# Expert stage of an audio tower: gathers issued ahead of scatters, two scatters in flight, 71 blocks

## The edit

In GpSimd's stream the gather of block b + 4 now comes ahead of the scatter of block b; it waits on its own for `wsel_done`, since VectorE reads the two weights out of the gather's buffer. Scatters alternate between two semaphores. A scatter waits for the one two before it, and for the one just before it only where that belongs to another expert: VectorE computes the count to wait for into `others`, and GpSimd loads it into a register. Padding alternates between two sets of 128 rows. TensorE keeps the expert's number from the up product for the down product one iteration later, and loads it again only at the start of each turn of the loop. There are 71 blocks.

```diff
-NBLOCK = 2 * T // P + NE
+NBLOCK = 2 * T // P + NE - 1
+TAIL = (NBLOCK - 1) // 4 * 4
...
+        same, others = rb("same", [1, NBLOCK]), sb("others", [1, NBLOCK], U32)
-        idx_out = [sb(f"idx_out{i}", [P, 1], U32) for i in range(2)]
+        idx_out = [sb(f"idx_out{i}", [P, 1], U32) for i in range(4)]
...
             def gather(b, slot):
+                if not isinstance(b, int) or b > 3:
+                    pool.wait_ge(wsel_done, b - 3)
+                    pool.sem_inc(pool_held, 1)
                 pool.tensor_copy(idx_in[slot][:], index[:, 0, bass.ds(b, 1)]).then_inc(idx_in_done, 1)
...
-            def scatter(b, par):
-                pool.tensor_copy(idx_out[par][:], index[:, 1, bass.ds(b, 1)]).then_inc(idx_out_done, 1)
+            def scatter(b, slot, rolled, more):
+                par = slot % 2
+                pool.tensor_copy(idx_out[slot][:], index[:, 1, bass.ds(b, 1)]).then_inc(idx_out_done, 1)
+                landed = pool.value_load(others[0:1, bass.ds(b, 1)], min_val=16, max_val=8 * NBLOCK + 8) if rolled else None
+                if more:
+                    gather(b + 4, slot)
                 pool.wait_ge(idx_out_done, b + 1)
                 pool.wait_ge(y_done, b + 1)
-                if not isinstance(b, int) or b > 0:
-                    pool.wait_ge(added, 16 * b)
+                if rolled:
+                    pool.wait_ge(added[par], 8 * (b - par))
+                    pool.wait_ge(added[1 - par], landed)
+                elif b > 0:
+                    pool.wait_ge(added[par], 16 * (b // 2))
+                    pool.wait_ge(added[1 - par], 16 * ((b + 1) // 2))
                 pool.sem_inc(pool_held, 1)
-                pool.indirect_dma_start(out_dram, bass.IndirectOffsetOnAxis(idx_out[par][:, 0:1], 0), y[par][:], None,
-                                        compute_op=ALU.add).then_inc(added, 16)
+                pool.indirect_dma_start(out_dram, bass.IndirectOffsetOnAxis(idx_out[slot][:, 0:1], 0), y[par][:], None,
+                                        compute_op=ALU.add).then_inc(added[par], 16)
...
+            step(V.tensor_tensor(same[:, 1:], expert_f[:, 1:], expert_f[:, :NBLOCK - 1], ALU.is_equal))
+            V.scalar_tensor_tensor(others[:, 1:], same[:, 1:], -16.0, others_all[0:1, 1:], ALU.mult, ALU.add).then_inc(experts_known, 1)
...
                 if not isinstance(b, int) or b > 1:
-                    dve.wait_ge(added, 16 * (b - 1))
+                    dve.wait_ge(added[par], 8 * (b - par))
...
-            def down(b, par):
-                e = expert_of(b)
+            def down(b, par, e):
...
-            with pe.Fori(1, NBLOCK // 4 - 1) as u:
+            with pe.Fori(1, TAIL // 4) as u:
+                e = expert_of(4 * u - 1)
                 for k in range(4):
-                    iteration(4 * u + k, k, True, True, True)
+                    e = iteration(4 * u + k, k, True, True, True, e)
...
+        "pad_row": f(p[:, None] + T + 1 + P * (np.arange(NBLOCK) % 2)),
+        "others_all": rows(16.0 * ((np.arange(NBLOCK) + 1) // 2)),
```

More of the change, by code:

```diff
@@ L1033, in routed_experts @@
         bank = [ctx.enter_context(nc.psum_tensor(f"d_bank{i}", [P, 512], F32)) for i in range(8)]
-        ident, before, expert_m8, expert_low, rows_full, part_1, part_pad, assign_ik, col = (small[n] for n in NEXT_TABLES)
+        ident, before, expert_m8, expert_low, rows_full, part_1, pad_row, assign_ik, col, others_all = (small[n] for n in NEXT_TABLES)
         before_16, ones = rb("before_16", [P, P], BF16), rb("ones", [P, P], BF16)
@@ L1094, in routed_experts @@
         hidden_T_full, hidden_T_taken = sem("hidden_T_full"), sem("hidden_T_taken")
-        down_full, y_done, added = sem("down_full"), sem("y_done"), sem("added")
+        down_full, y_done, added = sem("down_full"), sem("y_done"), [sem(f"added{i}") for i in range(2)]
         halves_flat = halves.rearrange("p s h n -> p (s h n)")
@@ L1106, in _ @@
             sp.wait_ge(zeroed, 1)
-            sp.dma_start(out_dram[T:T + P, :], zero[:]).then_inc(pad_rows, 16)
+            for i in range(2):
+                sp.dma_start(out_dram[T + i * P:T + (i + 1) * P, :], zero[:]).then_inc(pad_rows, 16)
             sp.wait_ge(weights_ready, 1)
@@ L1145, in _ @@
             iteration(0, 0, True, False, True)
-            with act.Fori(0, NBLOCK // 2 - 1) as u:
+            with act.Fori(0, TAIL // 2) as u:
                 b = 2 * u + 1
@@ L1149, in _ @@
                 iteration(b + 1, 0, True, True, True)
-            iteration(NBLOCK - 1, 1, True, True, False)
-            iteration(NBLOCK, 0, False, True, False)
+            for b in range(TAIL + 1, NBLOCK):
+                iteration(b, b % 2, True, True, b < NBLOCK - 1)
+            iteration(NBLOCK, NBLOCK % 2, False, True, False)
         @block.gpsimd
@@ L1171, in _ @@
             pool.wait_ge(weights_out, 16)
-            pool.wait_ge(pad_rows, 16)
+            pool.wait_ge(pad_rows, 2 * 16)
             def gather(b, slot):
+                if not isinstance(b, int) or b > 3:
+                    pool.wait_ge(wsel_done, b - 3)
+                    pool.sem_inc(pool_held, 1)
                 pool.tensor_copy(idx_in[slot][:], index[:, 0, bass.ds(b, 1)]).then_inc(idx_in_done, 1)
@@ L1187, in scatter @@
                 pool.sem_inc(pool_held, 1)
-                pool.indirect_dma_start(out_dram, bass.IndirectOffsetOnAxis(idx_out[par][:, 0:1], 0), y[par][:], None,
-                                        compute_op=ALU.add).then_inc(added, 16)
+                pool.indirect_dma_start(out_dram, bass.IndirectOffsetOnAxis(idx_out[slot][:, 0:1], 0), y[par][:], None,
+                                        compute_op=ALU.add).then_inc(added[par], 16)
             for b in range(4):
                 gather(b, b)
-            pool.wait_ge(experts_known, 1)
+            pool.wait_ge(experts_known, 2)
@@ L1194, in _ @@
             for e in sorted(set(range(NE)) - set(EARLY)):
                 load_halves(e)
-            def four(u, more):
+            for b in range(4):
+                scatter(b, b, False, True)
+            with pool.Fori(1, TAIL // 4 - 1) as u:
                 for k in range(4):
[L1199 to L1205, removed]
@@ L1206, in _ @@
-            four(NBLOCK // 4 - 1, False)
-            pool.wait_ge(added, 16 * NBLOCK)
+                    scatter(4 * u + k, k, True, True)
+            for b in range(TAIL - 4, NBLOCK):
+                scatter(b, b % 4, True, b + 4 < NBLOCK)
+            for par in range(2):
+                pool.wait_ge(added[par], 16 * ((NBLOCK + 1 - par) // 2))
         @block.vector
@@ L1276, in _ @@
             step(V.tensor_scalar(unused[:], listed[:, 0], 0.0, None, ALU.is_equal))
-            step(V.scalar_tensor_tensor(index_f[:, 1], unused[:], part_pad[:], token[:], ALU.mult, ALU.add))
+            step(V.tensor_tensor(unused[:], unused[:], pad_row[:], ALU.mult))
+            step(V.tensor_tensor(index_f[:, 1], unused[:], token[:], ALU.add))
             V.tensor_copy(index[:], index_f[:]).then_inc(routed, 1)
@@ L1317, in _ @@
                 iteration(b, b, True, b > 0, True)
-            with dve.Fori(1, NBLOCK // 4 - 1) as u:
+            with dve.Fori(1, TAIL // 4) as u:
                 for k in range(4):
                     iteration(4 * u + k, k, True, True, True)
-            for b in range(NBLOCK - 4, NBLOCK):
+            for b in range(TAIL, NBLOCK):
                 iteration(b, b % 4, True, True, b < NBLOCK - 1)
-            iteration(NBLOCK, 0, False, True, False)
+            iteration(NBLOCK, NBLOCK % 4, False, True, False)
         @block.tensor
@@ L1341, in _ @@
             pe.wait_ge(routed, 1)
-            pe.wait_ge(experts_known, 1)
+            pe.wait_ge(experts_known, 2)
             def transpose_x(b, slot):
@@ L1381, in down, with iteration @@
                 last.then_inc(down_full, 1)
-            def iteration(b, k, is_up, is_down, nxt):
+            def iteration(b, k, is_up, is_down, nxt, e_before=None):
                 e = expert_of(b) if is_up else None
@@ L1392, in iteration @@
                 if is_down:
-                    down(b - 1, (k + 1) % 2)
+                    down(b - 1, (k + 1) % 2, e_before)
+                return e
             transpose_x(0, 0)
+            e = None
             for b in range(4):
-                iteration(b, b, True, b > 0, True)
-            with pe.Fori(1, NBLOCK // 4 - 1) as u:
+                e = iteration(b, b, True, b > 0, True, e)
+            with pe.Fori(1, TAIL // 4) as u:
+                e = expert_of(4 * u - 1)
                 for k in range(4):
-                    iteration(4 * u + k, k, True, True, True)
-            for b in range(NBLOCK - 4, NBLOCK):
-                iteration(b, b % 4, True, True, b < NBLOCK - 1)
-            iteration(NBLOCK, 0, False, True, False)
+                    e = iteration(4 * u + k, k, True, True, True, e)
+            e = expert_of(TAIL - 1)
+            for b in range(TAIL, NBLOCK):
```

(11 more changed lines are left out.)

## The program it belongs to

```python
h = _L0_tok_ref(x, ...)                      # dilated attention
h = h + _L0_attn_ref(_layernorm(h), ...)     # causal window attention
h = h + _L0_ffn_ref(_layernorm(h), ...)      # experts

def _L0_ffn_ref(x, router_w, w1, w2, w3):    # 8 experts, TOP_K = 2, D_FF = 256
    logits = xf @ router_w.T
    topk_vals, topk_idx = jax.lax.top_k(logits, TOP_K)
    topk_weights = jax.nn.softmax(topk_vals, axis=-1)
    gate = jax.nn.silu(jnp.einsum('nd,edf->enf', xf, w1))
    value = jnp.einsum('nd,edf->enf', xf, w2)
    expert_out = jnp.einsum('enf,efd->end', gate * value, w3)
    selected = expert_out[topk_idx, tok]
    return jnp.sum(selected * topk_weights[..., None], axis=1)
```

## Where the time went without the edit

| what | value |
| --- | --- |
| time, median of 3 runs | 1465.06 us (1463.11 to 1465.51) |
| profiled execution, its own time | 1465.99 us |
| span in the profile | 1464.4 us |
| PE busy | 1353.8 us, 92% |
| POOL (GpSimd) busy | 611.9 us, 42% |
| expert stage, 1085 to 1340 us | PE busy 248.8 of 255 us, granted clock 1.00 |
| expert stage, 1340 us to the end | PE busy 108.5 of 124 us, granted clock 0.97 |
| scatter: GpSimd's instruction, issue to landing | 1.61 us, 4.7 us (longest 8.9) |
| gather: GpSimd's instruction, issue to landing | 1.01 us, 3.6 us (longest 6.8) |

### One profiled run, no edit

How to read it: one execution, slowest core, us unless ns; L and a number is a source line. 1 busy time by engine, 2 the same in 40 slices (tenths; PEclk the granted TensorE clock), 3 DMA queues, 4 the chain that set the end, 5 groups by cost and what they waited for, 6 DMA issues and landing times. The chain is left out here.

```text
span 1464.4 us, 32992 instructions
## 1 busy us (share of the span) xinstructions
PE 1353.8 (92%) x10609; PEld 1053.5 (72%) x10610; DVE 806.8 (55%) x1574; ACT 780.1 (53%) x3015; POOL 611.9 (42%) x736
## 2 busy tenths in 40 slices
PE   6999999999999589999999999963699999999996
PEld 5988898889888467777777777742466666666654
DVE  5545545554555467777777777738233333333332
ACT  6776767676767167777777777741122222222221
POOL 2556554445442223232332323216355555555553
PEclk9999999999999699999999999985799999999998
DMA  7244343224322321222212122219755555555554
GB/s 269 70 133 131 117 138 108 89 98 137 107 89 73 117 112 66 79 76 75 79 64 79 64 79 73 71 58 295 216 89 99 87 99 89 94 90 95 91 87 71
DMA packets 73246, 151.97 MB, mean 104 GB/s; under 512 B 13441, under 2 KB 15105, under 8 KB 72833
## 3 DMA queue, kind: packets, MB, share of 16 engines
q0 software_dynamic: 32256, 79.78, 24.2%
q1 hardware_dynamic: 40960, 71.81, 15.1%
HBM read 82.06 MB, written 69.50 MB: 103 GB/s over the span
## 5 line engine op out<-in xcount | busy, mean ns | idle before, releaser
L667 ACT ACTIVATE b_probs<-b_bank,b_neg_max 128x128 f32<-128x128 f32 x512 | 181.6, 399 | 30.9 <-DVE b_neg_max L772 30.9
L252 ACT ACTIVATE a_probs<-a_bank,a_neg_max 128x64 f32<-128x64 f32 x512 | 152.7, 410 | 78.0 <-DVE a_neg_max L334 78.0
L1364 PE MATMUL d_bank<-halves,d_xg_T_hi 128*128 x576 | 188.3, 408 | 2.3 <-DVE d_xg_T_lo L1288 2.3
L1188 POOL DMA_INDIRECT out<-d_y,d_idx_out x72 | 116.0, 1611 | 146.8 <-DMA out<-d_y,d_idx_out 108.2
L592 POOL TENSOR_TENSOR b_rstd<-b_var,b_minus_half 128x1 f32<-128x1 f32 x64 | 35.1, 548 | 333.5 <-DVE b_var L731 330.8
L386 PE MATMUL a_bank<-a_x_hi,wqkv_hi 128*128 128x256 f32 x512 | 146.8, 287 | 13.5 <-DVE wqkv_lo L293 10.9
L1380 PE MATMUL d_bank<-weights_arena,d_hidden_T 128*128 x288 | 143.3, 620 | 9.4 <-issue 7.7
L386 PE MATMUL a_bank<-a_x_lo,wqkv_hi 128*128 128x256 f32 x512 | 146.5, 286 | 0.0
L386 PE MATMUL a_bank<-a_x_hi,wqkv_lo 128*128 128x256 f32 x512 | 146.5, 286 | 0.0
L252 ACT ACTIVATION_READ_ACCUMULATOR a_probs<-a_bank,a_neg_max 128x1 f32 x512 | 139.1, 304 | 0.0
L245 ACT ACTIVATE a_k_blk<-a_bank,a_bqk_sb 32x256 f32<-32x256 f32 x256 | 119.3, 466 | 32.1 <-PE a_bank L386 28.9
(11 more groups left out here) (201 smaller groups left out, 3475.3 us busy)
## 6 DMA issues: line engine op xcount, KB each, us to landing
halves<-halves_dram POOLq DMA_DIRECT2D x16, 1024.0 KB, 13.6
a_x_raw<-x_pairs SPq DMA_DIRECT2D x16, 512.0 KB, 4.2
weights_arena<-w POOLq DMA_DIRECT2D x32, 256.0 KB, 3.3
h_dram<-h_out SPq DMA_DIRECT2D x32, 256.0 KB, 2.0
h1b_dram<-a_h1b SPq DMA_DIRECT2D x32, 256.0 KB, 4.2
halves_dram<-chunk_hi POOLq DMA_DIRECT2D x32, 256.0 KB, 2.3
halves_dram<-chunk_lo POOLq DMA_DIRECT2D x32, 256.0 KB, 2.9
next_h<-h_dram SPq DMA_DIRECT2D x32, 256.0 KB, 2.8
```

What stands on the lines that cost most here:

```text
L252: last = nc.scalar.activation(probs[a][:, h, :], bank[2 * a + i][:, (h % 8) * SEG:(h % 8 + 1) * SEG], ACT.Exp, bias=neg_max[a][:, h:h + 1] ...
L667: last = nc.scalar.activation(probs[:, g, j, :], bank[g][:, j * P:(j + 1) * P], ACT.Exp, bias=neg_max[:, h:h + 1], accum_out=sums[:, h:h + 1])
L1188: pool.indirect_dma_start(out_dram, bass.IndirectOffsetOnAxis(idx_out[par][:, 0:1], 0), y[par][:], None, compute_op=ALU.add).then_inc(adde ...
L1364: last = nc.tensor.matmul(bank[2 + par][:], x[:, kt], w, start=n == 0, stop=n == 3 * KT - 1)
```

## Measured

Faster: a run takes 3.1% less time than it did.

| what | before | after |
| --- | --- | --- |
| time, median | 1465.01 us (1463.11 to 1465.51) | 1418.86 us (1417.4 to 1419.46) |
| ratio after to before | | 0.9686, 95% interval 0.9674 to 0.9698 |
| span in the profile | 1464.4 us | 1417.9 us |
| first to last step of the experts' loop | 407.9 us, 71 steps | 363.7 us, 70 steps |
| last step to the end | 14.5 us | 10.6 us |

A forecast was written before the change was run, and what follows sets the result against it. TensorE was to set the pace, 5.48 us per step: 17 us less from the steps, one block's 5.7 us included, plus 3.7 us at the tail, together 21 us, less 2 us: 1465 - 19 = 1446 us, range 1437 to 1457.

The forecast's parts named there:

- One block fewer: Expert stage: 63.5 instead of 64.5 steps after the first ones; the block itself was put at 5.7 us of the 17 us.
- The chain of scatters reaches TensorE through the gathers: Expert stage: gather b + 4 stands behind scatter b on GpSimd, so TensorE's transposes waited 34 times for gathers, 13.6 us.
- The danger that the prediction named: GpSimd: a register load of 1.6 us or more makes it set 6.2 us per block, about 1480 us; slower had chance 0.05.
- TensorE's free pace is 5.40 us: Expert stage: TensorE's time per block when nothing holds it, from one first up-projection to the next, 1256.39 to 1261.79.
- 0.08 us for the turns of the loop: Expert stage: an estimate added to TensorE's free 5.40 us, giving 5.48 us per step.
- The first steps, 6.5 of them in 43 us: Start of the expert stage, where weights are loading: an estimated 6.5 steps, 43 us, with no gain expected.
- The last scatter starts about 0.9 us after y: Behind the last product: without the wait the scatter starts about 0.9 us after y, not at 1459.38, saving 3.7 us.
- The 2 us taken off for remaining long DMAs and added routing steps: Whole kernel: 2 us taken off the 21 us gain for longer DMAs that remain and routing steps added ahead.

## Afterwards

### Why the predicted gain was too small

The main cause of the gain: before, each scatter waited for the landing of the one before it, and the gathers stood behind them in GpSimd's in-order stream, so the chain of scatters and not TensorE set the pace, 5.75 us per step on average. With both taken away TensorE alone sets the pace, 5.17 us, and the steps average 5.20 us. The runs lead down from the kernel before in three stages: with only the expert's register kept it took 1462.9 instead of 1466.2 us (3 us; ratio 0.9972 to 0.9993). With everything else of the change added (71 blocks, the second semaphore, the register load on GpSimd) but the old order on GpSimd and one scatter in flight, it took 1458.4 us. Then the order and the overlap together bring 1418.9 us: 39.5 of the 46 us. The stages add up to 47 us, as the kernel before itself differed by 1 us between the chips. One block fewer is worth 4.7 us (1423.6 us with 72 blocks). The kept register is worth nothing in the new kernel (1417.3 us with the load put back).

Point by point:

- The chain of scatters reaches TensorE through the gathers, and the change takes it out: right. The direction and this mechanism held. The danger that the prediction named, a register load of 1.6 us or more on GpSimd, did not come: the load takes 0.29 us, and GpSimd still waits about 1 us per block. The time that the prediction gave for that case, 1480 us, doesn't follow from its own terms: 63.5 steps at 6.2 us and 43 us for the first steps come to about 1492 us.
- TensorE's free pace is 5.40 us, read from two up products in the trace, plus 0.08 us for the turns of the loop: this step failed. The pace was 5.17 us, with no extra at the turns. 63.5 steps at 0.31 us less are 19.7 us of the 27 us that the forecast missed. The two rows had no wait for a DMA on them, but they weren't free. Between them a 0.21 us gap, put down to "issue", stood between the token transpose and the down product, and its cause is shown: a late gather with a register load behind it. At that place the gather had landed at 1258.94 us, the register load started at 1258.98 us and the transpose at 1259.03 us. The load comes behind the wait for the gather in TensorE's stream. Held there until the landing, it could not run under the matmuls ahead of it. The traces from 1085 us on hold the three cases needed:
  - Load and late gather together, in the kernel before: 51 gathers landed 0.12 us or less before the transpose, and each time a gap of 0.21 to 0.52 us stands ahead of the down product. With the smaller gaps of the other blocks they make 21 us.
  - A late gather without the load, in the old kernel with only the register kept: 50 gathers as late, no gap.
  - The load without a late gather, put back into the changed kernel: 61 blocks, every gather at least 2.8 us ahead, no gap, a period of 5.17 us.
- The kernel before held the right number. Two of its first token transposes, whose gathers had been issued 10 us and more ahead, stand 5.18 us apart, with the register load in place:

```profile
1046.46 0.60 PE L1349 MATMUL d_bank<-small_ident,d_xg 128*128 128x128 f32 x4
...
1051.64 0.60 PE L1349 MATMUL d_bank<-small_ident,d_xg 128*128 128x128 f32 x4
```

- The first steps, 6.5 of them in 43 us, gain nothing: this failed too. In the changed kernel the 65 steps behind the first five run at 5.17 us, 336.2 us, which leaves 27.5 us for those five. 6.5 steps so counted take 27.5 + 1.5 x 5.17 = 35.3 us, 7.7 us less than put in. Late gathers cost time there as well: the step that waits for the gather of the fifth block, which stood behind the first scatter before and stands ahead of it now, took 10.6 us before and 6.9 us after.
- One block fewer: the prediction counted 5.7 us of its sum to it. Measured at the new pace it is 4.7 us.
- The last scatter starts about 0.9 us after y, 3.7 us saved: right, it started 0.79 us after y, and the tail is 3.9 us shorter.
- The 2 us taken off for remaining long DMAs and added routing steps: no DMA wait held TensorE from 1085 us on. The first step started 1.6 us later, but its start differs by up to 3.6 us between kernels with the same routing, so a cost of the routing steps is not shown.

The two edits to GpSimd's stream do not add. With one scatter in flight the order of the gathers is worth 0.3 us, within the spread; with two in flight it is worth 23 us. The overlap is worth 16 us with the gather behind and 39 us with it ahead. There are two limits one above the other: the chain of landings (5.65 to 5.75 us per step), and the loop from TensorE through y, scatter and gather back to the transpose (with two scatters allowed but the gather behind its scatter 386.5 / 70 = 5.52 us per step). Each has to go before the 5.17 us below them shows.

What "two in flight" bought is less the transfers' overlap than the missing wait. A scatter takes 4.7 us to land, less than TensorE's 5.17 us. Before, the next one started 0.9 us (median) behind that landing, which makes 5.6 us. In the changed kernel the median start is 0.4 us behind the landing, and only 10 of 70 scatters started before the one ahead had landed.

The Trainium skill, page "TensorE: Matmul & The Clock Gate", section "Part 2: What happens when you issue a matmul", says that the sequencer takes up the next instruction as soon as it has handed over the one before and doesn't wait for the matmul's end. By that a short register load hides behind running matmuls; the run with the load put back agrees, with no gap for a 0.30 us load in any block from 1085 us on.

The Trainium skill, page "DMA: Bandwidth & Descriptors", section "Rules for kernel authors", says that an accumulating DMA and another access to the same bytes must not be in flight together. That is why the change lets scatters overlap only within an expert, and gives padding two sets of rows; no run here shows what would happen without it.

### What to carry to other kernels

When a change is to free an engine, look for its pace in a stretch of the trace where its inputs were ready long ahead (often the first turns, fed by the prologue), and not merely between two rows that show no wait: an engine whose input comes just in time pays small "issue" gaps that vanish with the lateness. The start times of the sequencer's own rows tell which it is: a register load that starts only when the input lands is one that cannot hide. In an in-order stream that issues DMAs for both ends of a pipeline, write down every loop with its length; taking out the longest exposes the next, so two edits can each look small and be large together. And judge an engine by work done per microsecond, since a modelled busy share of 98% here hid 10% of the pace.

### What the runs showed of the hardware

- A 0.30 us register load in TensorE's stream left no gap in any of 61 blocks whose gathers had landed 2.8 us or more before their transpose. Behind a wait for a gather that landed 0.12 us or less before, it left a gap of 0.21 to 0.52 us, in 51 of 51 blocks. Without the load there was none in 50 blocks with gathers as late.
- At the turn of the loop two loads together were followed by a gap of mostly 1.0 to 1.4 us where gathers were late, and by the usual 0.24 us in the changed kernel, where they were early.
- An adding indirect scatter of 128 rows of 2 KB took 4.7 us from issue to landing and 4.8 us where two were allowed in flight (medians between 1200 and 1340 us); the gathers took 3.5 and 3.4 us.
